# Splitting the transfers of 125 partitions in a fused graph and expert kernel, with fuller gathers and the zeroing moved

## What was changed

- Transfers between memory and 125 partitions (x, the table and its attention terms, `yg`, `xn_d`, the output) are issued as two, one of partitions 0 to 111 and one of 112 to 124.
- The attention gathers take 128 rows: `e0src`, `e0dst`, `tdst`, `tsrc` have 128 partitions, the index tiles are set to zero first and loaded later in the queue; the arithmetic reads 125 of them.
- The zeroing of the expert buffer stands ahead of the rbf stores, and no longer waits for the attention gathers.
- VectorE normalises each fold right behind its attention instead of one fold later, and ScalarE copies the turned tiles of a fold in that fold instead of two later; it waits for the rbf stores in fold 0 instead of fold 2.

```diff
+ROWS_16 = P // 16 * 16
+ROW_PARTS = ((0, ROWS_16), (ROWS_16, P))
+LANDED = 16 * len(ROW_PARTS)
...
-        e0src = sb("e0src", [P, TILES], I32)
+        e0src = sb("e0src", [HALF, TILES], I32)
...
-        tdst = place("tdst", 19288, [P, TILES, TAB])
+        tdst = place("tdst", 19288, [HALF, TILES, TAB])
...
-                sp.dma_start(x[:, f * FOLD:(f + 1) * FOLD, :], xv[:, f * FOLD:(f + 1) * FOLD, :]).then_inc(x_in[f], 16)
+                for lo, hi in ROW_PARTS:
+                    sp.dma_start(x[lo:hi, f * FOLD:(f + 1) * FOLD, :], xv[lo:hi, f * FOLD:(f + 1) * FOLD, :]).then_inc(x_in[f], 16)
...
-                    sp.dma_start(e0src[:], A["src"][0:N_NODES].rearrange("(p t) -> p t", t=TILES)).then_inc(idx_in, 16)
...
+            sp.wait_ge(idx_in, 2)
+            sp.dma_start(e0src[0:P], A["src"][0:N_NODES].rearrange("(p t) -> p t", t=TILES)).then_inc(idx_in, 16)
...
-                sp.dma_start(tv[:, fs, :], tab[:, fs, :]).then_inc(tab_stored, 16)
-                sp.dma_start(av[:, fs, :], tab[:, fs, D:D + HEADS]).then_inc(tab_stored, 16)
+                for lo, hi in ROW_PARTS:
+                    sp.dma_start(tv[lo:hi, fs, :], tab[lo:hi, fs, :]).then_inc(tab_stored, 16)
+                    sp.dma_start(av[lo:hi, fs, :], tab[lo:hi, fs, D:D + HEADS]).then_inc(tab_stored, 16)
+
+            sp.wait_ge(consts_ready, 1)
+            step = 128 * ZROWS
+            for q in range(0, EXPERTS * SLOTS, step):
+                sp.dma_start(buf_d[q:q + step, :].rearrange("(p r) d -> p (r d)", p=128), zeros[:]).then_inc(buf_zeroed, 16)
...
-            sp.wait_ge(att_in[FOLDS - 2], 2 * FOLD * 16)
-
-            sp.wait_ge(consts_ready, 1)
-            step = 128 * ZROWS
-            for q in range(0, EXPERTS * SLOTS, step):
-                sp.dma_start(buf_d[q:q + step, :].rearrange("(p r) d -> p (r d)", p=128), zeros[:]).then_inc(buf_zeroed, 16)
...
-                sp.dma_start(yg[:, fs, :], yv[:, fs, :]).then_inc(y_in[f], 16)
+                for lo, hi in ROW_PARTS:
+                    sp.dma_start(yg[lo:hi, fs, :], yv[lo:hi, fs, :]).then_inc(y_in[f], 16)
...
-                    sp.dma_start(nv[:, fs, :], xn[:, fs, 0:D]).then_inc(xn_stored, 16)
+                    for lo, hi in ROW_PARTS:
+                        sp.dma_start(nv[lo:hi, fs, :], xn[lo:hi, fs, 0:D]).then_inc(xn_stored, 16)
...
-                sp.dma_start(ov[:, fs, :], x[:, fs, :]).then_inc(stored, 16)
+                for lo, hi in ROW_PARTS:
+                    sp.dma_start(ov[lo:hi, fs, :], x[lo:hi, fs, :]).then_inc(stored, 16)
...
+            pool.memset(e0src[:], 0).then_inc(idx_in, 1)
+            pool.memset(e0dst[:], 0).then_inc(idx_in, 1)
...
-            for f in range(FOLDS + 2):
-                if f < FOLDS:
-                    fs = slice(f * FOLD, (f + 1) * FOLD)
-                    act.wait_ge(att_shift, f + 1)
-                    act.activation(sm8[:, 1, fs, 0:HEADS], sm8[:, 0, fs, 0:HEADS], ACT.Exp).then_inc(att_exp, 1)
-                if f == 2:
+            for f in range(FOLDS):
+                fs = slice(f * FOLD, (f + 1) * FOLD)
+                act.wait_ge(att_shift, f + 1)
+                act.activation(sm8[:, 1, fs, 0:HEADS], sm8[:, 0, fs, 0:HEADS], ACT.Exp).then_inc(att_exp, 1)
+                ln_sqrt(1, f)
+                if f == 0:
                     act.wait_ge(rbf_stored, 2 * 16 * len(RBF_PIECES))
-                if f >= 2:
-                    turn_copies(1, f - 2)
-                if f < FOLDS:
-                    ln_sqrt(1, f)
+                turn_copies(1, f)
...
-            for f in range(FOLDS + 1):
-                if f < FOLDS:
-                    attend(f)
-                    ln_stats(1, f)
-                if f >= 1:
-                    ln_apply(1, f - 1)
+            for f in range(FOLDS):
+                attend(f)
+                ln_stats(1, f)
+                ln_apply(1, f)
```

More of the change, by code:

```diff
@@ L170, in build @@
         slot_i = sb("slot_i", [P, TILES], I32)
-        e0src = sb("e0src", [P, TILES], I32)
-        e0dst = sb("e0dst", [P, TILES], I32)
+        e0src = sb("e0src", [HALF, TILES], I32)
+        e0dst = sb("e0dst", [HALF, TILES], I32)
         wf1 = sb("wf1", [N_RBF, D])
@@ L210, in build @@
         tab = place("tab", 12688, [P, TILES, TAB])
-        tdst = place("tdst", 19288, [P, TILES, TAB])
-        tsrc = place("tsrc", 25888, [P, TILES, HEADS])
+        tdst = place("tdst", 19288, [HALF, TILES, TAB])
+        tsrc = place("tsrc", 25888, [HALF, TILES, HEADS])
         zeros = place("zeros", 38304, [128, ZROWS * ROW])
@@ L577, in _ @@
                     sp.dma_start(waug[:, :, 0:D], A["gnn_w"].rearrange("(k p) d -> p k d", p=HALF)).then_inc(gnn_w_in, 16)
-                    sp.dma_start(e0src[:], A["src"][0:N_NODES].rearrange("(p t) -> p t", t=TILES)).then_inc(idx_in, 16)
-                    sp.dma_start(e0dst[:], A["dst"][0:N_NODES].rearrange("(p t) -> p t", t=TILES)).then_inc(idx_in, 16)
             sp.dma_start(chan[:], A["chan"]).then_inc(vec_in, 16)
+            sp.wait_ge(idx_in, 2)
+            sp.dma_start(e0src[0:P], A["src"][0:N_NODES].rearrange("(p t) -> p t", t=TILES)).then_inc(idx_in, 16)
+            sp.dma_start(e0dst[0:P], A["dst"][0:N_NODES].rearrange("(p t) -> p t", t=TILES)).then_inc(idx_in, 16)
             sp.dma_start(src_w[:], A["src_w"]).then_inc(src_in, 16)
@@ L745, in windows @@
                 store_nodes()
-                sp.wait_ge(xn_stored, 16 * FOLDS)
+                sp.wait_ge(xn_stored, LANDED * FOLDS)
                 for c in range(2):
@@ L801, in _ @@
                 sp.wait_ge(d3_added, (EXPERTS - 1) * TILES + (f + 1) * FOLD)
-                sp.dma_start(ov[:, fs, :], x[:, fs, :]).then_inc(stored, 16)
-            sp.wait_ge(stored, 16 * FOLDS)
+                for lo, hi in ROW_PARTS:
+                    sp.dma_start(ov[lo:hi, fs, :], x[lo:hi, fs, :]).then_inc(stored, 16)
+            sp.wait_ge(stored, LANDED * FOLDS)
         @block.gpsimd
@@ L837, in _ @@
                       allow_small_or_imprecise_dtypes=True).then_inc(consts_ready, 1)
-            pool.wait_ge(idx_in, 32)
-            pool.wait_ge(tab_stored, 32 * FOLDS)
+            pool.wait_ge(idx_in, 34)
+            pool.wait_ge(tab_stored, 2 * LANDED * FOLDS)
             for t in range(TILES):
@@ L877, in _ @@
                 fs = slice(f * FOLD, (f + 1) * FOLD)
-                pool.wait_ge(y_in[f], 2 * 16)
+                pool.wait_ge(y_in[f], 2 * LANDED)
                 pool.tensor_tensor(x[:, fs, :], x[:, fs, :], yg[:, fs, :], ALU.add).then_inc(y_added, 1)
@@ L915, in gathers @@
                 pool.wait_ge(agg_zeroed, N_ZERO * 16)
-                pool.wait_ge(xn_stored, 16 * FOLDS)
+                pool.wait_ge(xn_stored, LANDED * FOLDS)
                 copy_gather_indices(0, 0, False)
@@ L1503, in half_high_copy @@
             def half_high_copy(i):
-                act.wait_ge(half_landed[i % NB], (i // NB + 3) * 16)
+                act.wait_ge(half_landed[i % NB], (i // NB + 1) * 16 + 2 * LANDED)
                 if i >= NH:
@@ L1653, in _ @@
                 if f < FOLDS:
-                    dve.wait_ge(x_in[f], 16)
+                    dve.wait_ge(x_in[f], LANDED)
                     ln_stats(0, f)
@@ L1695, in attend @@
                 s4, e4 = sm8[:, 0, fs, 0:HEADS], sm8[:, 1, fs, 0:HEADS]
-                step(dve.tensor_tensor(s4, tsrc[:, fs, :], tdst[:, fs, D + HEADS:TAB], ALU.add))
+                step(dve.tensor_tensor(s4, tsrc[0:P, fs, :], tdst[0:P, fs, D + HEADS:TAB], ALU.add))
                 step(dve.scalar_tensor_tensor(s4, s4, LEAK, s4, ALU.mult, ALU.max))
@@ L1704, in attend @@
                 for h in range(HEADS):
-                    hd = tdst[:, fs, h * HEAD_D:(h + 1) * HEAD_D]
+                    hd = tdst[0:P, fs, h * HEAD_D:(h + 1) * HEAD_D]
                     ins = dve.tensor_tensor(hd, hd, sm8[:, 1, fs, h:h + 1].to_broadcast([P, FOLD, HEAD_D]), ALU.mult)
                 step(ins)
-                step(dve.tensor_tensor(tdst[:, fs, 0:2 * HEAD_D], tdst[:, fs, 0:2 * HEAD_D], tdst[:, fs, 2 * HEAD_D:4 * HEAD_D], ALU.add))
-                step(dve.tensor_tensor(tdst[:, fs, 0:HEAD_D], tdst[:, fs, 0:HEAD_D], tdst[:, fs, HEAD_D:2 * HEAD_D], ALU.add))
+                step(dve.tensor_tensor(tdst[0:P, fs, 0:2 * HEAD_D], tdst[0:P, fs, 0:2 * HEAD_D], tdst[0:P, fs, 2 * HEAD_D:4 * HEAD_D], ALU.add))
+                step(dve.tensor_tensor(tdst[0:P, fs, 0:HEAD_D], tdst[0:P, fs, 0:HEAD_D], tdst[0:P, fs, HEAD_D:2 * HEAD_D], ALU.add))
                 for h in range(HEADS):
                     xh = x[:, fs, h * HEAD_D:(h + 1) * HEAD_D]
-                    ins = dve.tensor_tensor(xh, xh, tdst[:, fs, 0:HEAD_D], ALU.add)
+                    ins = dve.tensor_tensor(xh, xh, tdst[0:P, fs, 0:HEAD_D], ALU.add)
                 step(ins)
@@ L1717, in count_blocks @@
                 dve.wait_ge(src_in, 16 * (1 + len(RBF_PIECES)))
-                dve.wait_ge(tab_stored, 32 * FOLDS)
+                dve.wait_ge(tab_stored, 2 * LANDED * FOLDS)
```

(2 more changed lines are left out.)

## What the kernel has to compute

```python
# x: 3125 x 256; src, dst: 53125 edges; all f32
x = x + gnn0(layernorm(x))      # xt = ln @ W in 4 heads; alpha = softmax over heads of
                                # leaky_relu(alpha_l[src] + alpha_r[dst]) for the first 3125 edges;
                                # sum over heads of alpha * xt[dst], repeated for each head
x = x + ffn0(layernorm(x))      # top-1 of 8 experts, capacity 489, 256 -> 1024 -> 256, times the gate
x = x + gnn1(layernorm(x))      # per edge: x[dst] * filter(rbf); summed by src; 2 layers; batch norm
x = x + ffn1(layernorm(x))      # 8 dense experts of 3 layers, mixed by softmax weights
```

## The kernel as it stood

| what | us |
|---|---|
| median of three runs (lowest, highest) | 1816.78 (1814.35, 1819.56) |
| the profiled execution's own time | 1817.36 |
| its span | 1815.6 |
| busy: TensorE matmul, VectorE, ScalarE, GpSimd | 1421.9, 1163.4, 991.6, 635.7 |
| share of hardware-queue transfers of the 16 DMA engines' span | 33.8% |

### Its profile

The page is one execution under the profiler, slowest core; times in us unless marked ns, Lnnn a source line. Parts: engine busy times, 40 slices in busy tenths (PEclk is TensorE's granted clock), DMA queues, the critical chain, the costliest instruction groups (busy, mean ns, idle before and its releaser), DMA issues.

```text
span 1815.6 us, 34214 instructions
## 1 busy us (share of the span) xinstructions
PE 1421.9 (78%) x9211; PEld 1290.0 (71%) x9211; DVE 1163.4 (64%) x2506; ACT 991.6 (55%) x1866; POOL 635.7 (35%) x575
## 2 busy tenths in 40 slices
PE   4303229999048888888888859999779999999998
PEld 3203219998048888888888858888557799999997
DVE  5475787777637776677776758656464555555554
ACT  1212116666037777777777744444426566666664
POOL 0085342222427777777777760000100001111100
PEclk9655559999569999999999989999869999999999
DMA  6456048334346666666666649877100000000001
GB/s 176 129 189 189 26 149 277 127 122 157 112 133 197 202 196 193 201 198 197 201 198 193 198 148 401 306 287 277 49 18 1 1 19 18 18 18 18 1 0 71
DMA packets 117024, 254.61 MB, mean 140 GB/s; under 512 B 27860, under 2 KB 64462, under 8 KB 110542
## 3 DMA queue, kind: packets, MB, share of 16 engines
q1 hardware_dynamic: 88240, 189.72, 33.8%
q0 software_dynamic: 28704, 63.94, 9.6%
HBM read 157.00 MB, written 98.21 MB: 141 GB/s over the span
## 4 chain that ended last, share of the span: by engine, by line
PE 48%; DVE 13%; issue 8%; ACT 5%; DMA 3%; DVEq 1%; SPq 0%; POOL 0%; ACTq 0%; POOLq 0%
PE psum L566 31%; PE psum L1177 6%; DVE msgs L1996 5%; PE psum L1106 2%; DVE xws L1981 2%; ACT eh L1486 2%; PE psum L1161 1%; PE psum L1160 1%; PE psum L1181 1%; PE psum L1180 1%; DVE xn L1630 1%; ACT ends_x L1493 1%; DMA xn_d<-xn 1%; PE psum L1308 1%; DMA msg_d<-msgs 1%
## 5 line engine op out<-in xcount | busy, mean ns | idle before, releaser
L925 POOL DMA_INDIRECT msg_d<-msgs x416 | 423.2, 1017 | 170.7 <-DVE msgs L1996 127.8
L566 PE MATMUL psum<-wf2s,eh 128*128 128x256 f32 x2496 | 374.2, 286 | 100.5 <-DVE xws L1981 100.3
L566 PEld LDWEIGHTS psum<-wf2s,eh 128*128 128x128 f32 x2496 | 326.9, 191 | 121.7 <-DVE msgs L1996 94.0
L2127 DVE TENSOR_TENSOR h<-h_full,h 128x500 fp32r<-128x500 f32 (+1 forms) x224 | 152.5, 685 | 181.1 <-ACT h L1598 181.1
L1493 ACT ACTIVATE ends_x<-psum 128x256 f32<-128x256 f32 x416 | 161.8, 389 | 141.6 <-PE psum L1161 135.3
L1598 ACT ACTIVATE h_full<-psum,shf,scl 128x500 f32<-128x500 f32 (+1 forms) x224 | 163.0, 728 | 125.9 <-PE psum L566 124.4
L941 POOL CAST dw<-dw_full 128x1536 fp32r<-128x1536 f32 x8 | 13.0, 1627 | 590.4 <-PE psum L566 363.7
L1996 DVE TENSOR_TENSOR msgs<-psum,ends_x 128x256 f32<-128x256 f32 x416 | 174.6, 420 | 55.1 <-ACT ends_x L1493 54.7
L1986 DVE TENSOR_TENSOR eh<-eh_full,eh 128x512 fp32r<-128x512 f32 x208 | 144.1, 693 | 75.8 <-ACT eh L1486 62.7
L1598 ACT ACTIVATE h<-psum,shf,scl 128x500 fp32r<-128x500 f32 (+1 forms) x224 | 162.4, 725 | 0.0
L566 PEld LDWEIGHTS psum<-dw,h 128*125 128x125 f32 x1200 | 149.6, 186 | 12.7 <-DVE x_sb L2148 7.4
(11 more groups left out here) (247 smaller groups left out, 2558.1 us busy)
## 6 DMA issues: line engine op xcount, KB each, us to landing
half_in<-msg_d SPq DMA_DIRECT2D x50, 1161.0 KB
drow<-in_dst SPq DMA_DIRECT2D x104, 256.0 KB
w_full<-in_w SPq DMA_DIRECT2D x16, 1024.0 KB, 5.8
xw<-xn_d SPq DMA_DIRECT2D x208, 64.0 KB
msg_d<-zeros SPq DMA_DIRECT2D x25, 387.0 KB, 10.7
att3s<-att_high_d SPq DMA_DIRECT2D x208, 40.0 KB
msg_d<-msgs POOLq DMA_INDIRECT x416
rbf_full<-in_rbf_t SPq DMA_DIRECT2D x5, 832.0 KB, 17.8
```

What stands on the lines that cost most here:

```text
L566: ins = pe.matmul(dst, l[i], r[j], start=first and at == 0, stop=last and at == n - 1)
L925: pool.indirect_dma_start(msg_d, bass.IndirectOffsetOnAxis(ap=msgs[b][:, t, D + 1:MSG_ROW].bitcast(I32), axis=0), msgs[b][:, t, :], None, ...
L2127: dve.tensor_tensor(dst[1][:, o, 0:m], h_full[layer][o][:, 0:m], dst[0][:, o, 0:m].bitcast(F32), ALU.subtract).then_inc(low, 1)
```

## Measured

Run time went down by 3.0%.

| | before | after |
|---|---|---|
| median, us (lowest to highest, 4 runs each) | 1816.72 (1814.35 to 1819.56) | 1762.39 (1761.65 to 1763.73) |
| span of the profiled execution, us | 1815.6 | 1760.8 |

The ratio is 0.9701, with a 95% interval of 0.9684 to 0.9718: 54 us less, inside the range given, 1.6 us under the forecast.

What follows compares the result with a forecast made beforehand. The prediction took the touched stretches to be bound by transfers of 125 partitions and the gathers behind them. Gains of 24 (to the logits), 25 (nodes) and 3.5 us (end) sum to 52.5, so about 1764 us, range 1750 to 1788.

Steps and rivals of the forecast that it cites:

- Up to the gate logits: Start to gate logits: rows down at about 68, first fold near 91, logits about 173 instead of 197.7: 24 us.
- the new chain of one fold after another: Attention stage: one fold after another, put at 16 us a fold, against about 15.2 for gather issue.
- For the nodes: Node stage: loading and adding y ends some 6 us sooner, last store 16.1 becomes about 4, less queue; together 25 us.
- At the end: From the issue of the last store at 1807.8 to the end at 1815.6: 3.5 us less.
- The strongest way to a slower time: Stores: each 13-row piece uses one engine, no gain; more issues and longer chain cost some 8 us: 1825; slower 0.03.

## Afterwards

### Why the prediction came out right, and which of its terms were off

**The main cause is the division of the transfers.** The prediction took it that a transfer of 125 partitions runs on five of the 16 DMA engines, one of 112 on all and one of 13 on up to 13. The kernel before with the split alone took 1770.3 us against 1819.4 on the same chip, ratio 0.9733 (0.9717 to 0.9749), of 0.9701 for the full change. The full change without the split took 1809.4, ratio 0.9945. That it is the row counts and not the second transfer was shown by pieces of 115 and 10 partitions: as many transfers and bytes, and 1807.7 us. Read it off the DMA share while the store of node rows runs: 0.34 at 121 GB/s undivided, 0.38 at 126 with 115 and 10, 0.99 at 311 with 112 and 13. The prediction got its five engines from a share of 0.29, close to 5/16. That share was too low, as its window ran 1.8 us past the end of the store; 0.34 is still nearer to 5/16 (0.31) than to 6/16 (0.38), so the conclusion was sounder than the reading. No trace here counts the engines themselves. The Trainium skill states the rule, on its page "DMA: Bandwidth & Descriptors", section "Why a DMA increments its semaphore by 16 and not by 1": a transfer uses the largest number of engines up to 16 that divides the slowest dimension of both sides. By that rule 125 and 115 rows get five engines, 112 get 16, 13 get 13 and ten get ten. The three shares agree with it, and so does the small step from 121 to 126 GB/s: the busiest engines would carry 24 rows instead of 25, an estimated 4% less by that rule.

**Up to the gate logits the prediction said 24 us; it was 31.6.** This term was mis-sized, in several steps.
- It left VectorE's last table copy where it was, at 62.7 us; it came at 55.5. The first weights arrived 2.2 us earlier (VectorE waited 8.6 instead of 10.9 us for them) and the wait of 2.0 us for x went. Some 3 us more fell in the stretch where TensorE, ScalarE and VectorE pass tiles on; the granted clock over the first 60 us was 0.97 of the full level instead of 0.91, but no run isolates that. At least a part of this does not hang on the division: with the whole change except the division the copy came at 58.3 us, also at 0.97, so some 4.4 of the 7.2 us came without it. The rows were down at about 61.6 us, not 68, VectorE was through with the rbf pieces at 66.6, not 74, and the first fold started at 85.4, not 91.
- It took 16 us a fold for the new chain of one fold after another. That was measured as 16.04. But it compared this with 15.2 us a fold of gather issue, and the gathers of 128 rows needed only 12.5. It had the two nearly equal, and missed that with the faster gathers the new order alone set the pace: with the old order put back and the rest kept, the kernel took 1752.6 us (ratio 0.963 against 0.9701 for the full change), and the logits came at 153.6 us instead of 166.1.
- Its own figures give more than its 173 us: 91 for the first fold, four folds of 16 and the 22.0 us that the last fold and its tail took before (175.7 to 197.7) make 177. Only at about 15.2 us a fold do they come to 174. In the trace the first two folds are 11.1 us apart and the others 16, and from the last fold to the logits it is 21.8.

**For the nodes it said 25 us; it was 22.8.** The loading and adding of y ended 4.1 us sooner and not 6. Measured from the start of the loads of `yg`, the last normalised row came after 34.1 instead of 38.1 us. All pieces now arrive together, so GpSimd adds five times without a gap (14.3 us), and while it does VectorE's five normalising instructions of one fold took 7.34 us where those after it took 1.70. The rest is the store: from the last normalised row to the first use by the windows 7.8 us instead of 26.5, or 18.7 less. Of these, 12.5 are the last store itself (16.07 to 3.60) and 6.1 the queue in front of it (6.6 to 0.5), which the prediction had at about 12 and, as the rest of its 25, at 7.

**At the end it said 3.5 us; it was 3.9** (8.1 to 4.1 us from the last addition to the end of the span).

**What the sum left out:** the windows and the last mixture took 3.6 us more after than before (1288.7 against 1285.0 us). The cause stays open. The four other kernels with the split or the new order gave 1287.3 to 1289.0 us for this stretch; the one with old order, 125-row gathers and the zeroing moved gave 1283.6. No kernel was profiled twice, so it is not known whether this is the kernel or the single execution; the timed executions of one kernel lie up to 8 us apart (1747.4 to 1755.4 with the old order).

So it was luck that the total came within 2 us: a term 7.6 us too small was balanced by one 2.2 us too large and by 3.6 us that were in no term. The strongest way to a slower time, pieces of 13 rows on a single engine, did not show: the last store of node rows took 3.60 us in the chain, where 16.07 stood.

**What each part is worth at the logits**, by one profile of each kernel: the split 24.2 us (173.6 against 197.7); the moved zeroing 4.1 on top (169.5); 128 rows in the gathers 15.9 (153.6); the new order of the folds -12.5 (166.1). These are good to a few us only. The last table copy, which stands ahead of the zeroing and of the gathers, came at 54.9, 56.9 and 54.8 us in the first three of these kernels; counted from it the zeroing is worth 6.1 (with the later load of the index tiles, which was changed with it) and the 128 rows 13.8. And as the kernel with everything but the split had the copy 4.4 us earlier than the kernel before, some of the 24.2 may not be the split's.

### What to carry to other kernels

Where a transfer's partition count is not a multiple of 16, look at the DMA share while it runs alone, in a window that ends before it does: a share well below one (0.34 here) may mean that few engines carry it, and dividing off the rows beyond the multiple of 16 can then be worth more than the other parts of a change (49 us here, against 10 for the rest). When several parts go in together, measure each: here an order of folds meant to shorten the tail cost 12.5 us at the logits, because with faster gathers it had become the bound. Price a faster feed by what will bind next, not by what bound before.

### What was unexpected in the hardware

- Gathers of 128 rows are cheaper for GpSimd to issue than gathers of 125: 0.95 against 1.21 us each, though they move more rows. The software queue also shows 26,704 packets instead of 28,704, which is 40 fewer for each of the 50 gathers; back at 125 rows it shows 28,704 again.
- A queue of transfers is held by the slow ones in front: with pieces of 115 rows four of the five stores of node rows kept the issuing queue for 3.4 to 4.8 us each; with 112 and 13 an issue took about 0.5 us.
- While GpSimd added from and to SBUF, VectorE's normalising was held: five instructions took 7.34 us beside it and 1.70 alone, and the longest took 2.97 us, about as long as one addition (2.88). Not all of VectorE's work was: five instructions of the statistics took 1.73 us beside it and 1.72 alone.
